# A step's two sums added by an accumulating DMA in even chunks

### What is the reference?

```python
e = stack([tbl_f[ids[:, f]] for f in range(33)], axis=1)      # (2048, 33, 128)
row, col = triu_indices(33, k=1)                              # 528 pairs of fields
inner = e[:, row] * e[:, col]                                 # (2048, 528, 128)
fm = relu(einsum('bpd,ad->bpa', inner, attn_W) + attn_b)
scores = einsum('ba,bpa->bp', gnn_feature, fm)
attn = softmax(scores, axis=1)
attn_output = einsum('bp,bpd->bd', attn, inner) * 100.0
h = concatenate([gnn_feature, attn_output, gnn_feature], axis=1)
h = maximum(h @ W_top1 + b_top1, 0.0)                         # (384, 512)
h = maximum(h @ W_top2 + b_top2, 0.0)                         # (512, 256)
y = h @ W_top3                                                # (2048, 1)
```

### Which lines change?

In every even chunk the two sums of each step are now added, and chunk 5 has no addition of its own any more. ScalarE multiplies pair 0 of a step by `g_cross` in place (`align`), one step behind its evictions, and GpSimd issues two DMA transfers per even chunk that add pair 0 onto pair 1 in SBUF, two steps at a time (`add_pairs`). The score of an even chunk has pair 1 alone and moves to the end of the following odd chunk; that of an odd chunk stays in the middle of the following even one. `high` grows from 6 to 8 steps, the mixing weights `w_rows` go from two buffers to one, the signs are placed at the last step of a chunk instead of its first, and the exponentials are waited for at the end of a tile's first odd chunk. The diff is cut by declarations and by calls whose only change is an argument left out.

```diff
@@ -66,12 +66,12 @@
 PAIRED = 2
 HALVES = 2
 WAVES = PAIRED * HALVES
-HIGH_STEPS = 3 * R // 2
+HIGH_STEPS = 2 * R
 ROWS = P // 2
 PER_ROWS = Q // 2
 SLOTS = 2 * PAIRED
 SUM_BEHIND = 2
-ONE_SUM = 5
+ADDED_BEHIND = 6
 RING = 3
 GUESTS_AT = R // 2
 H1, H2 = 512, 256
@@ -139,7 +139,7 @@
 
 def high_slot(k, j):
 
-    return R // 2 * k + j if j < R // 2 else R // 2 + j
+    return R * k + j
 
 
 def positive(engine, semaphore, count):
@@ -215,7 +215,7 @@
         skewed = sb("skewed", [P, F * (FX + 1)])
         folded = sb("folded", [P, FM, FM])
 
-        w_rows = sb("w_rows", [P, 2, R * CHUNKS, ROWS])
+        w_rows = sb("w_rows", [P, R * CHUNKS, ROWS])
         mixed = sb("mixed", [P, Q, 2 * R, FM])
         ao = sb("ao", [P, B])
 
@@ -330,17 +331,17 @@
                 sp.wait_ge(x_stored[u % TURNS_HELD], 16 * (u // TURNS_HELD + 1))
                 sp.dma_start(x_mix[u % 2][:], x_dram[u]).then_inc(mix_loaded[u % 2], 16)
 
-            def turn_weights(t, parity):
+            def turn_weights(t):
 
                 sp.wait_ge(folded_ready, t + 1)
                 sp.dma_start(w_dram[bass.ds(t, 1)].rearrange("one b i k -> (one b) (i k)"),
                              folded[:].rearrange("p i k -> p (i k)")).then_inc(w_stored, 16)
                 sp.wait_ge(w_stored, 16 * (t + 1))
-                sp.wait_ge(mix_ready, 2 + CHUNKS * max(t - 1, 0))
+                sp.wait_ge(mix_ready, 2 + CHUNKS * t)
 
                 for q in range(Q):
                     at = FM * (q % PER_ROWS)
-                    sp.dma_start(w_rows[FM * q:FM * (q + 1), parity, :, at:at + FM],
+                    sp.dma_start(w_rows[FM * q:FM * (q + 1), :, at:at + FM],
                                  w_dram[bass.ds(t, 1)].rearrange("one (rc q) i k -> q i (one rc) k", q=Q)[q]
                                  ).then_inc(w_loaded, 16)
 
@@ -407,6 +408,14 @@
                     pool.wait_ge(x_stored[k], 16 * (v // TURNS_HELD))
                 for r in range(R):
                     gather(x_turn[:, k, r, :], R * v + r).then_inc(turn_loaded[k], 16)
+
+            def add_pairs(n):
+
+                for j in range(0, R, 2):
+                    steps = slice(high_slot(0, j), high_slot(0, j) + 2)
+                    pool.wait_ge(aligned, R * (n // 2) + j + 2)
+                    pool.wait_ge(sum_ready, SLOTS + PAIRED * (R * n + j + 2))
+                    pool.dma_start(high[:, steps, 1], high[:, steps, 0], accum_op=ALU.add).then_inc(added, 16)
 
             def gather_last(t):
 
@@ -429,6 +438,10 @@
                 if v % CHUNKS == 0:
                     gather_last(v // CHUNKS)
                 gather_chunk(v)
+                if v >= ADDED_BEHIND and v % 2 == 0:
+                    add_pairs(v - ADDED_BEHIND)
+            for n in range(ALL_CHUNKS - ADDED_BEHIND, ALL_CHUNKS, 2):
+                add_pairs(n)
 
         @block.scalar
         def _(act):
@@ -443,14 +456,19 @@
                         act.wait_ge(sum_ready, PAIRED * s + pair + 1)
                     elif pair == 0 and j == 0:
                         act.wait_ge(scored, n + 1)
-                    elif pair == 0 and j == R // 2:
-                        act.wait_ge(scored, n + 2)
                     act.wait_ge(raw_ready, WAVES * (s + R) + w + 1)
                     into = high[:, high_slot(k, j), pair] if half else low[:, PAIRED * (j % 2) + pair]
                     act.activation(
                         into.rearrange("p (c n) -> p c n", c=2), raw[:, at_ring:at_ring + 2, 0:HALF], ACT.Relu,
                         bias=g_shift[:, at] if half else bias[:, HALVES * pair:HALVES * pair + 1],
                         scale=g_size[:, at] if half else 1.0).then_inc(hidden_ready, 1)
+
+            def align(n, j):
+
+                first = high[:, high_slot(0, j), 0]
+                act.wait_ge(sum_ready, SLOTS + PAIRED * (R * n + j) + 1)
+                act.activation(first, first, ACT.Copy, scale=g_cross[:, R * (n // 2) + j:R * (n // 2) + j + 1]
+                               ).then_inc(aligned, 1)
 
             def copy_mix(u, slot):
 
@@ -506,6 +524,10 @@
                     if n % CHUNKS == 1 and n > 1 and j < 2:
                         exp(n // CHUNKS - 1, j)
                     relu(R * n + j, n, n % 2, j)
+                    if n % 2 == 0 and j > 0:
+                        align(n, j - 1)
+                    elif n % 2 == 1 and j == 0:
+                        align(n - 1, R - 1)
 
             act.wait_ge(small_in, 16)
             act.activation(row_sum[:], bias[:, 0:2], ACT.Exp)
@@ -581,11 +603,9 @@
             for pair in range(PAIRED):
                 w = HALVES * pair + 1
                 dve.tensor_scalar(shift[:, pair], size[:, pair], bias[:, w:w + 1], None, ALU.mult).then_inc(g_step, 1)
-            of_tile = g_sign[:].rearrange("p (t s j) -> p j t s", t=TILES, j=PAIRED)
-            of_one = of_tile[:, :, :, R * ONE_SUM:R * (ONE_SUM + 1)]
-            dve.tensor_tensor(g_cross[:].rearrange("p (t s) -> p t s", t=TILES), of_one[:, 0], of_one[:, 1], ALU.mult
+            of_even = g_sign[:].rearrange("p (n s j) -> p j n s", n=ALL_CHUNKS, j=PAIRED)[:, :, 0:ALL_CHUNKS:2]
+            dve.tensor_tensor(g_cross[:].rearrange("p (n s) -> p n s", s=R), of_even[:, 0], of_even[:, 1], ALU.mult
                               ).then_inc(g_step, 1)
-            dve.wait_ge(g_step, G_STEPS + 1)
 
             def multiply(s, m, tile_parity, parity):
 
@@ -616,13 +636,6 @@
                     dve.scalar_tensor_tensor(out=upper, in0=low[:, PAIRED * (j % 2) + pair],
                                              scalar=g_low[:, bass.ds(PAIRED * s + pair, 1)], in1=upper,
                                              op0=ALU.mult, op1=ALU.add).then_inc(sum_ready, 1)
-
-            def add_pairs(s, t, k, j):
-
-                first, second = [high[:, high_slot(k, j), pair] for pair in range(PAIRED)]
-                dve.wait_ge(sum_ready, SLOTS + PAIRED * (s + 1))
-                dve.scalar_tensor_tensor(out=second, in0=first, scalar=g_cross[:, bass.ds(R * t + j, 1)], in1=second,
-                                         op0=ALU.mult, op1=ALU.add).then_inc(crossed, 1)
 
             def find_max(t):
                 dve.wait_ge(scored, 2 + CHUNKS * (t + 1))
@@ -673,15 +686,13 @@
                     for j in range(R):
                         m = R * (c + k) + j
                         multiply(STEPS * t + m, m, parity, j)
-                        if j == 0:
+                        if j == R - 1:
                             place_signs(n, k)
                         if softmax and k == 1 and j == 0:
                             find_max(t - 1)
                         if type(t) is not int or t > 0 or type(c) is not int or m >= SUM_BEHIND:
-                            s, old_k, old_j = STEPS * t + m - SUM_BEHIND, k if j >= SUM_BEHIND else 1 - k, (j - SUM_BEHIND) % R
-                            add_halves(s, old_k, old_j)
-                            if (m - SUM_BEHIND) // R == ONE_SUM:
-                                add_pairs(s, t, old_k, old_j)
+                            add_halves(STEPS * t + m - SUM_BEHIND, k if j >= SUM_BEHIND else 1 - k,
+                                       (j - SUM_BEHIND) % R)
                         if softmax and k == 1 and j == 3:
                             fold(t - 1)
                         if mixes and k == 0 and j == 3:
@@ -792,15 +803,15 @@
                 at = SIGN_AT - Q * (n % CHUNKS)
                 pe.wait_ge(sign_ready, n + 1)
                 pe.wait_ge(sum_ready, SLOTS + PAIRED * R * (n + 1))
-                one_sum = n % CHUNKS == ONE_SUM
-                if one_sum:
-                    pe.wait_ge(crossed, R * (n // CHUNKS + 1))
+                opening = 1 if n % 2 == 0 else 0
+                if opening == 1:
+                    pe.wait_ge(added, 16 * R // 2 * (n // 2 + 1))
                 for h in range(2):
-                    for pair in range(1 if one_sum else 0, PAIRED):
+                    for pair in range(opening, PAIRED):
                         for j in range(R):
                             last = pe.matmul(scores[QCOLS * j:QCOLS * (j + 1), h, 0:HALF], sign_col[k][:, j, pair, at:at + QCOLS],
                                              high[:, high_slot(k, j), pair, h * HALF:(h + 1) * HALF],
-                                             start=first and pair == 0, stop=False, skip_group_check=True)
+                                             start=first and pair == opening, stop=False, skip_group_check=True)
                 last.then_inc(scored, 1)
 
             def guests(n):
@@ -827,12 +838,14 @@
                 elif n == 1:
                     evicted(R * n + GUESTS_AT - 1, WAVES - RING)
                     turn(n + TURN_AHEAD, 0, wave_slot(n, GUESTS_AT, 0))
+                if n % 2 == 0 and n > 0:
+                    score(n - 1, 1)
+                hide(n, 2)
+                hide(n, 3)
                 if n % CHUNKS == 1:
```

(21 more changed lines are left out.)

### What does the profiler show before the change?

How to read it: one execution, slowest core, us unless ns; L and a number is a source line. 1 busy time by engine, 2 the same in 40 slices (tenths; PEclk the granted TensorE clock), 3 DMA queues, 4 the chain that set the end, 5 groups by cost and what they waited for, 6 DMA issues and landing times.

```text
span 2233.6 us, 94322 instructions
## 1 busy us (share of the span) xinstructions
PE 2224.7 (100%) x41972; PEld 1324.2 (59%) x41972; DVE 2136.0 (96%) x1987; ACT 1728.1 (77%) x2381; POOL 1050.6 (47%) x536
## 2 busy tenths in 40 slices
PE   9999999999999999999999999999999999999999
PEld 5555565565665655555655655656556555555654
DVE  7899999999999999999999999999999999999994
ACT  7777877877877777877877877777777778778773
POOL 8855444645545536445545436435356344445000
PEclk9999999999999999999999999999999999999999
DMA  5212121121211212122121211212122121211103
GB/s 176 59 41 63 56 69 44 52 73 44 72 47 56 72 38 73 53 58 60 51 59 59 69 41 55 75 40 77 50 55 66 49 61 57 68 44 53 51 31 95
DMA packets 125727, 134.67 MB, mean 60 GB/s; under 512 B 79732, under 2 KB 80388, under 8 KB 124676
## 3 DMA queue, kind: packets, MB, share of 16 engines
q1 hardware_dynamic: 108420, 93.96, 14.3%
q0 software_dynamic: 16896, 34.64, 6.1%
HBM read 83.44 MB, written 45.10 MB: 58 GB/s over the span
## 4 chain that ended last, share of the span: by engine, by line
PE 99%; DMA 0%; ACT 0%; DVE 0%; issue 0%; SPq 0%; POOL 0%; DVEq 0%; POOLq 0%
PE raw L785 82%; PE scores L801 10%; PE raw L754 3%; PE raw L736 2%; PE raw L877 1%; PE raw L873 0%; PE raw L843 0%; PE scores L843 0%; PE raw L848 0%; DMA weights_scratch<-folded 0%; DMA x_mix<-x_scratch 0%; ACT high L450 0%; DVE products L597 0%; PE scores L754 0%; SPq L343 0%
## 5 line engine op out<-in xcount | busy, mean ns | idle before, releaser
L785 PE MATMUL raw<-products,attn_wt 128*32 128x264 f32 x32768 | 1846.7, 386 | 0.8 <-ACT high L450 0.5
L785 PEld LDWEIGHTS raw<-products,attn_wt 128*32 128x32 f32 x32768 | 1071.4, 110 | 752.2 <-issue 3.8
L399 POOL DMA_INDIRECT x_turn<-in_tables,ids_sb x512 | 1023.4, 1999 | 801.3 <-PE raw L736 656.4
L597 DVE TENSOR_TENSOR products<-xt 128x2112 f32<-128x2112 f32 x512 | 1203.3, 2350 | 2.5 <-issue 2.5
L450 ACT ACTIVATE low<-raw,small_sb 128x528 f32<-128x528 f32 x1024 | 718.9, 702 | 291.4 <-PE raw L785 258.4
L450 ACT ACTIVATE high<-raw,g_shift,g_size 128x528 f32<-128x528 f32 x1024 | 811.8, 793 | 141.5 <-PE raw L785 45.1
L616 DVE SCALAR_TENSOR_TENSOR high<-low,g_low,high 128x528 f32<-128x528 f32 x1024 | 741.2, 761 | 31.8 <-ACT high L450 30.4
L801 PE MATMUL scores<-high,sign_col 128*32 128x264 f32 x3840 | 238.8, 388 | 0.0
L801 PEld LDWEIGHTS scores<-high,sign_col 128*32 128x32 f32 x3840 | 118.7, 110 | 81.4 <-issue 0.8
L399 POOL DMA_INDIRECT x_last<-in_tables,ids_sb x16 | 21.6, 1349 | 215.9 <-PE raw L736 215.3
L667 DVE TENSOR_REDUCE ao<-mixed 128x1024 f32 (+1 forms) x64 | 78.2, 1222 | 8.6 <-DVE mixed L663 1.0
(11 more groups left out here) (58 smaller groups left out, 228.2 us busy)
## 6 DMA issues: line engine op xcount, KB each, us to landing
x_scratch<-x_turn SPq DMA_DIRECT2D x128, 256.0 KB, 3.4
x_mix<-x_scratch SPq DMA_DIRECT2D x128, 256.0 KB
x_turn<-in_tables,ids_sb POOLq DMA_INDIRECT x512, 4.5
weights_scratch<-folded SPq DMA_DIRECT2D x16, 512.0 KB, 2.8
w_rows<-weights_scratch SPq DMA_DIRECT2D x64, 128.0 KB, 3.6
layer_scratch<-xt SPq DMA_DIRECT2D x1, 3072.0 KB, 13.4
high<-layer_scratch SPq DMA_DIRECT2D x2, 1024.0 KB, 5.8
high<-in_gnn_t SPq DMA_DIRECT2D x4, 256.0 KB, 5.6
```

What stands on the lines that cost most here:

```text
L399: return pool.indirect_dma_start(out, None, table, bass.IndirectOffsetOnAxis(ap=ids_sb[:, at:at + 1], axis=0))
L597: dve.tensor_tensor(products[parity][:].rearrange("p (q s i) -> p q s i", q=Q, i=F), left, right, ALU.mult).then_inc(products_ready, 1)
L785: last = pe.matmul(raw[UNITS * q:UNITS * (q + 1), at_ring + c, 0:HALF], attn_wt[:, UNITS * w:UNITS * (w + 1)], products[j][:, at:at + HALF ...
```

### How fast was the old version?

| what | value |
|---|---|
| time, median of 3 runs | 2240.16 us (2239.91 to 2241.07) |
| the profiled execution's own time | 2235.47 us |
| its span | 2233.6 us |
| TensorE busy | 2224.7 us, granted clock 1.00 |
| VectorE busy | 2136.0 us |
| ScalarE busy | 1728.1 us |
| GpSimd busy | 1050.6 us |
| the kernel's pair additions on VectorE (L624) | 64, 49.2 us |

### What happened to the run time?

Change in run time: -0.67%.

The changed kernel takes 2226.28 us (median of 4 runs, 2225.57 to 2227.06) against 2240.61 us of the kernel before on the same chip (2239.91 to 2242.74): a ratio of 0.9933, interval 0.9919 to 0.9947. It is faster, by 14.3 us, where 38 were forecast.

The account below looks back on a forecast made before the run. TensorE was taken to bound the kernel, busy for the whole span: 2240.2 us less 47.8 of score matmuls gives 2192.4, plus about 10 us of ScalarE stall, so 2202 us expected, range 2189 to 2250.

Parts of the forecast that it names:

- What the change takes off TensorE: TensorE's score matmuls: 48 fewer per tile, 768 in all at 62 ns each, 47.8 us less, 2240.2 becomes 2192.4.
- the 9 us before the score: Odd chunk: second accumulating transfer can start after about one and a half of four steps, leaving 2.5 x 3.6 us.
- ScalarE's backlog: First odd chunk of each tile: aligns plus two 0.74 us exponentials stall about 1 us or less, 10 us in all.
- The accumulating transfers in the steady state: Odd chunks: a transfer of 256 rows takes perhaps 7 to 9 us, close, but likely just inside the 9 us available.
- The strongest way to the other side: Accumulating DMA takes some 11 us; TensorE waits 2 us in 64 odd chunks, about 2320 us; slower by over 0.2%: 0.22.
- VectorE stays just behind: VectorE, busy 2136.0 us, loses 64 additions (49.2 us), about as much as TensorE, so it stays just behind.

### Why the prediction had the right sign and the wrong size

The forecast was 2202 us, 38 us faster; measured were 2226.28 against 2240.61 us, 14.3 us faster (ratio 0.9933, 0.9919 to 0.9947).

- **What the change takes off TensorE: right in kind, 5 us too large.** The forecast took 768 score matmuls at 62 ns, their busy time divided by their number, 47.8 us. With the sign passes and the transfers both left out the kernel took 2194.92 us against 2237.79, so 42.9 us. The cadence gives about that: from the start of a score to the start of what follows it is 1.78 us for 32 matmuls, not the 1.99 us of busy time, and 0.89 us for 16; 48 x 0.89 = 42.7, of which 1.4 us are lost again at the start, where TensorE now waits for the fields of chunk 3. The spans of the two traces differ by 41.7. The busy time of a group runs on under the start of the next one, so it overstates what goes when the group goes.

- **The main cause of the missing gain: one wait of 19.3 us at the start, which the forecast did not have.** This is the step that failed. An even chunk's score needs two accumulating transfers, which GpSimd issues once ScalarE has multiplied pair 0 by the product of the two signs (the sign passes). The forecast asked only whether the second one lands within the 9 us before the score, and took it that GpSimd issues it as soon as it may. In the steady state it does land in time: the trace has no wait for a transfer after the first chunks. At the start the question is another one: when does GpSimd come to it? It executes in order, and the two transfers of chunk 0 stand behind the gathers of chunk 6. At the start it is working off the prefetches of the first chunks without a pause, one gather taking 0.94 us while VectorE is idle and up to 3.43 us beside a product of VectorE, so it reached the transfers at 63.9 us, and they had landed at 73.3; TensorE had been ready since 54.1. With the transfers of chunk 0 issued after the gathers of chunk 4 instead, and nothing else changed, the kernel took 2212.5 us (2206.62 to 2219.35) against 2226.28, 14 us less, or 8 by the ratios to the kernel before (0.9898 and 0.9933); in the trace of its quickest run the wait was 1.5 us, while the transfers took 9.6 us from issue to score as before. With chunk 0 at full score and no transfer, the wait only moved to chunk 2 (14.7 us; 2220.53 us); with chunks 0 and 2 at full score it was gone, and the kernel took 2205.99 us, 20 us less than the change (19 by the ratios, 0.9848 and 0.9933) and 33 us less than the kernel before on its chip (2239.40). So it is GpSimd's lag over the first chunks, and not a slow first transfer.

Why a gather takes longer beside VectorE shows in four rows of the changed kernel:

```profile
42.98 3.43 POOL L400 DMA_INDIRECT x_turn<-in_tables,ids_sb  x1 [0.30 <-issue]
43.13 2.36 DVE L617 TENSOR_TENSOR products<-xt 128x2112 f32<-128x2112 f32 x1
...
1119.76 1.32 POOL L418 DMA_DIRECT2D high<-high  x1 [1.32 <-ACT high L470]
1119.85 2.35 DVE L617 TENSOR_TENSOR products<-xt 128x2112 f32<-128x2112 f32 x1
```

The gather, which takes its row numbers from SBUF, starts 0.15 us before a product and ends 0.9 us after it. The accumulating transfer, which has no row numbers to read, starts 0.09 us before a product and is issued 1.1 us before that product ends. By the Trainium skill, page "SBUF — State Buffer", section "SBUF: two separate sides", VectorE and GpSimd share a pair of SBUF ports, which one instruction holds to its end, and a VectorE instruction with two SBUF inputs, as this product is, gets in the way only of a GpSimd instruction that reads SBUF. Both pairs of rows agree with that; that the reading of the row numbers is what waits is inferred, and no run left it out.

- **The clock after the wait, not in the forecast.** The granted clock was 1.00 before the wait, a mean of 0.61 during it and 0.77 in the 12 us behind it; a score of 16 took 1.99 us instead of 1.07 and 128 products 9.19 instead of 7.30 us. That is 2.8 us on top of 19.3. A wait of 14.7 us, before the score of chunk 2 in the kernel with chunk 0 at full score, was followed by the same: 1.99 and 9.11 us. With the wait cut to 1.5 us the score took 1.10 us and the products 7.33.

- **ScalarE's backlog: right in place, somewhat less than said.** The forecast had about 1 us or less of stall per tile in its first odd chunk, 10 us in all, because a sign pass uses up ScalarE's spare time in a step and the two exponentials of the softmax come on top. The trace has 384 products in 22.06 us there instead of 21.54, 15 x 0.52 = 7.8 us, and TensorE's weight loads wait twice for ScalarE's eviction. Leaving out the passes brought it back to 21.55 us, and the kernel with no wait at the start was 6.2 us faster without them on the same chip (2199.78 against 2205.99 us); with that wait in place the medians differ by 6.4 us, 3.4 by the ratios.

- **The accumulating transfers in the steady state: right.** The strongest way to the other side was that they take some 11 us and hold up TensorE in all 64 chunks, about 2320 us. Those of the first even chunk took 9.5 us from issue to landing, two together (63.87 to 73.34 us). With chunks 0 and 2 at full score TensorE waited for none of the other 124, the second transfer of chunk 4 being issued 8.7 us before its score. Without the sign passes, that kernel took 2199.78 us against 2194.92 for the one with no transfers at all: 4.9 us more by the medians, 2.7 by the ratios (0.9822 and 0.981), 6.4 by the spans of the traces, and 1.8 of these are the two full scores. Four chunks take 66.1 us in both traces; the rest, 4.6 us of the spans over the whole kernel, lies in two single waits before mixing steps (2.3 us), after the last chunk (1.8) and at the start (0.4). The software queue's share of the DMA engines rose from 6.1 to 24.3%.

- **VectorE stays just behind: right.** It fell from 2136.0 to 2094.1 us of busy time, and no wait of TensorE in the changed kernel's trace is put down to it.

- **After the last chunk, 3 us more, not in the forecast.** TensorE waits 2.75 us for the last tile's mixing inputs where it waited 1.15, and the granted clock is 0.77 in the mean of the next 7.5 us, where it was 1.00 before the change. Between the store of the weights and the issue of their reload lie 5.5 us in place of 4.1, and 4.0 in the kernel with neither passes nor transfers. It is not that the weights now have one buffer in place of two: the mixing step that has to release the buffer ended at 2174.8 us, and the reload was issued at 2178.45. In all six kernels with accumulating transfers that time is 5.3 to 5.7 us; why the store lands later in them stays open.

The sum closes: 42.7 - 22.1 (wait and clock) - 1.4 (the fields of chunk 3, which TensorE now waits for because the score in front of them has moved) - 7.8 (ScalarE's backlog) - 3.0 (after the last chunk) = 8.4 us, and the spans of the two profiled executions differ by 8.3. The medians differ by 6.0 us more, mostly because the profiled execution of the kernel before was a quick one, 2235.47 us against a median of 2240.61; that of the changed kernel was the slowest of its four, 2227.06 against 2226.28.

### What carries over to other kernels?

A transfer that an engine issues in order has two times to check: how long it takes, and when the engine comes to it. Read the second from the timeline of the issuing engine in the first microseconds as well as in the steady state: an engine that has half of its time free on average may be a whole stage behind while it works off the prefetches. And take the gain of matmuls left out from the distance between the starts of neighbouring groups, not from their busy time.

### What did the runs show of the hardware?

- The same gather on GpSimd took 0.94 us when VectorE stood still and up to 3.43 us beside VectorE's products (2.35 us each), the gathers then following VectorE's cadence of 3.6 us; this was in the trace of the kernel before already, and it set the cost of the change. Transfers from SBUF to SBUF were issued beside the same products in 1.2 to 1.3 us.
- Two accumulating transfers of 528 KB from SBUF to SBUF per two chunks, beside the other traffic, did not stretch the other engines' instructions: VectorE's additions took 762 ns in place of 761, ScalarE's evictions 700 and 791 in place of 702 and 793.
- A wait of TensorE of 19.3 us cost 2.8 us more by the granted clock behind it, one of 14.7 us 2.7 us; waits of 1.5 us cost nothing more. After the last chunk a wait of 2.75 us was followed by a mean granted clock of 0.77 over 7.5 us, and one of 2.66 us in another kernel by 1.00; what makes the difference stays open.
